# Attention operands in float32r parts with four key groups per 128-row tile, the causal mask moved off TensorE, and a new job order

**Profile.** One profiled execution on the slowest core, in us unless ns is written; L12 is line 12 of the kernel. 1 busy time (PEld: TensorE's weight loads), 2 busy tenths in 40 slices (PEclk: granted clock), 3 DMA queues, 4 the chain that ended last, 5 costly groups with the idle time before them and its releaser, 6 DMA issues. The chain is left out here.

```text
span 1067.8 us, 18775 instructions
## 1 busy us (share of the span) xinstructions
PE 936.2 (88%) x6691; PEld 685.4 (64%) x6691; DVE 740.8 (69%) x1425; ACT 614.1 (58%) x1023; POOL 472.2 (44%) x436
## 2 busy tenths in 40 slices
PE   3998899999943769999989999999699889999996
PEld 2676689998732435555555555554366668889984
DVE  5548677886786887777777887683244693788766
ACT  3555246776523447867666867757455533667653
POOL 2384457767522105161515241000136543776854
PEclk9999899999965699999999999999889999999998
DMA  8151112331500000000000000000033320223117
GB/s 239 40 177 28 45 30 50 95 91 45 158 15 0 1 2 2 2 1 3 2 4 2 2 2 1 3 1 2 11 99 94 104 64 11 54 78 108 41 61 211
DMA packets 79902, 52.85 MB, mean 49 GB/s; under 512 B 13376, under 2 KB 72640, under 8 KB 79808
## 3 DMA queue, kind: packets, MB, share of 16 engines
q1 hardware_dynamic: 73216, 39.68, 12.9%
q0 software_dynamic: 5120, 10.82, 3.7%
q10 hardware_dynamic: 1472, 1.12, 0.4%
HBM read 31.28 MB, written 20.19 MB: 48 GB/s over the span
## 5 line engine op out<-in xcount | busy, mean ns | idle before, releaser
L1408 DVE TENSOR_REDUCE a_negm<-ps 128x1 bf16<-128x384 f32 (+3 forms) x352 | 217.8, 640 | 65.9 <-PE ps L1502 63.4
L516 ACT ACTIVATE silu<-ps 128x512 f32<-128x512 f32 (+1 forms) x256 | 132.8, 519 | 219.1 <-PE ps L950 218.5
L786 DVE TENSOR_TENSOR h<-ps,silu 128x512 f32<-128x512 f32 (+1 forms) x256 | 150.5, 588 | 153.2 <-ACT silu L516 150.4
L1313 ACT ACTIVATE a_pm<-ps 128x1024 f32<-128x1024 f32 x160 | 164.1, 1028 | 77.0 <-PE ps L1523 75.3
L1500 PE MATMUL ps<-a_kt,a_qt 128*128 128x384 bf16 (+3 forms) x512 | 138.2, 313 | 17.5 <-DVE a_negm L1408 15.5
L523 ACT CAST h_hi<-h 128x320 fp32r<-128x320 f32 (+1 forms) x240 | 126.7, 528 | 28.1 <-DVE h L786 28.1
L1521 PE MATMUL ps<-a_qt,a_kt 128*128 128x384 bf16 (+3 forms) x512 | 116.4, 302 | 8.2 <-DMA a_qt<-a_nmt 3.9
L406 POOL TENSOR_TENSOR h_lo<-h,h_hi 128x512 fp32r<-128x512 f32 x58 | 78.5, 1355 | 98.2 <-ACT h_hi L523 98.1
L793 DVE TENSOR_TENSOR h_lo<-h,h_hi 128x320 fp32r<-128x320 f32 (+1 forms) x182 | 115.8, 636 | 0.0
L1500 PEld LDWEIGHTS ps<-a_kt,a_qt 128*128 128x128 bf16 x512 | 51.3, 101 | 95.4 <-DVE a_negm L1408 65.2
L1502 PE MATMUL ps<-mask_qk,ident_b 128*128 128x128 bf16 x512 | 101.1, 226 | 0.0
(11 more groups left out here) (239 smaller groups left out, 2132.1 us busy)
## 6 DMA issues: line engine op xcount, KB each, us to landing
routed_rows<-zero SPq DMA_DIRECT2D x16, 512.0 KB, 5.7
first<-routed_rows SPq DMA_DIRECT2D x20, 256.0 KB, 5.1
xn_rows<-xn SPq DMA_DIRECT2D x16, 256.0 KB, 2.4
wraw<-rg SPq DMA_DIRECT2D x16, 256.0 KB, 3.0
wraw<-ru SPq DMA_DIRECT2D x16, 256.0 KB, 3.6
wraw<-rd SPq DMA_DIRECT2D x16, 256.0 KB, 4.0
wraw<-routed_rows SPq DMA_DIRECT2D x12, 256.0 KB, 4.5
x<-x_in SPq DMA_DIRECT2D x4, 512.0 KB, 9.7
```

The source lines that it names most:

```text
L516: act.activation(s_[:, n % 2, 0:width(n)], ps[:, 2 * (n % 2), 0:width(n)], ACT.Silu).then_inc(S["silu_made"], 1)
L786: dve.tensor_tensor(h_[:, n % SPLITS, 0:w], ps[:, 2 * (n % 2) + 1, 0:w], s_[:, n % 2, 0:w], ALU.mult)\
L1313: act.activation(pm[j % 2][:, c, :], ps[:, bank:bank + 2, :].rearrange("p b c -> p (b c)"), ACT.Exp, scale=SC).then_inc(A["exp_made"], 1)
L1408: dve.tensor_reduce(negm[:, t, h:h + w], src, AX, ALU.max, negate=True).then_inc(A["m_reduced"], 1)
```

**Starting point.**

| | before |
|---|---|
| median of 3 (lowest to highest) | 1070.05 us (1067.91 to 1070.26) |
| profiled execution: own time / span | 1069.62 us / 1067.8 us |
| TensorE busy | 936.2 us (88%) |
| VectorE busy | 740.8 us (69%) |
| ScalarE busy | 614.1 us (58%) |
| GpSimd busy | 472.2 us (44%) |

**Computes.**

```python
def attention(x, w_qkv, w_proj, q_gain):          # 16 heads of 8, 4 key/value heads, 512 positions, 8 batches
    qkv = ternary_linear(x, w_qkv)
    q, k = rms_norm(q), rms_norm(k)
    q, k = apply_rotary_emb(q, cos, sin), apply_rotary_emb(k, cos, sin)
    q = q * q_gain[None, None, :, None]
    scores = einsum('bqhd,bkhd->bhqk', q, repeat(k, 4)) / sqrt(8)
    scores = where(causal, scores, -inf)
    y = einsum('bhqk,bkhd->bqhd', softmax(scores), repeat(v, 4))
    return ternary_linear(rms_norm(y), w_proj)

x = x + 0.5 * ffn(layernorm(x)); x = x + attention(layernorm(x)); x = x + 0.5 * ffn(layernorm(x))
# ffn: 8 experts of which 2 per token (router, capacity 640, hidden size 512), and a shared expert (hidden size 1024)
```

**Modification.**

- Queries and keys are kept as float32r. A query has the same high part twice and a low part (3 x 8 contraction rows), a key its high part, its low part and the high part again; row 24 is the row of the maximum. So 32 rows hold a head, and a 128-row tile holds one head of each of the four key groups. The query operand is transposed in 4 jobs of 4 float32 transposes per batch instead of 4 of 8 bfloat16 ones, the keys in 1 job of 4 instead of 2 of 8.
- The two mask matmuls are gone. VectorE adds the mask while it takes the maximum (tensor_tensor_reduce, one instruction per head and query tile, 512 in all, instead of 352 tensor_reduce), and GpSimd zeroes the masked part of the diagonal tiles of the exponentials (affine_select, 160 in all).
- The maxima are made and placed in halves of 8 heads. The key and query buffers are three instead of two.
- The norm's root is made by ScalarE (logarithm and exponential) with a refinement on GpSimd, in place of GpSimd's power; the rotation and layer normalisation of batches 1 to 7 move from VectorE to GpSimd.
- Jobs have positions on a common axis, each engine with shifts of its own; no loop is left, the order is unrolled.
- In the feed-forward stages, 28 of the 128 units (before: 8) use the unsplit float32 hidden values in the down projection (one float32 matmul in place of three float32r ones, and no high and low parts); the sum of the two routed rows moves from GpSimd to VectorE.

The diff, cut to its core:

```diff
-HS = 64
-NEG_ROW = 32
+RG = 32
+NEG_ROW = 24
 SEG = SHT
 assert SEG == 2 * RT
 BEFORE = 6
 RUN = 8
+ROUTE = 19
+LIST = ROUTE + 19
 UNITS = (CHUNKS + NE) * SEG
 AHEAD = 3
...
-WHOLE = tuple(range(SEG))
+WHOLE = (*range(SEG), *range(ROUTE, LIST + 1), *range(UNITS - SEG, UNITS))
 SPLIT = [n for n in range(UNITS) if n not in WHOLE]
-ROUTE = 19
-LIST = ROUTE + 17
-LOW_POOL = [n for n in SPLIT if n < LIST + 1]
+LOW_POOL = [n for n in SPLIT if n < ROUTE]
 LOW_DVE = [n for n in SPLIT if n not in LOW_POOL]
 FIRST = SEG + 2
...
-                            dve.wait_ge(S["r_summed"], C0 + c + 1)
+                            dve.wait_ge(s_back[c], 32 * (f + 1))
                             xc = x[:, TPB * c:TPB * (c + 1), :]
                             if c < CHUNKS - 1:
                                 dve.wait_ge(S["x_added"], C0 + c + 1)
-                            dve.tensor_tensor(xc, xc, back[c][:, 0], ALU.add).then_inc(S["r_added"], 1)
+                            mine.link(dve.tensor_tensor(xc, xc, back[c][:, 0], ALU.add))
+                            dve.tensor_tensor(xc, xc, back[c][:, 1], ALU.add).then_inc(S["r_added"], 1)
...
-                r_ = [t_(f"r{i}", [P, TPB, HK, HD], BF16) for i in range(3)]
-                qn = t_("qn", [P, TPB, NH, HS], BF16)
-                kn = t_("kn", [P, TPB, NKV, 2, HS], BF16)
-
-                qt = [t_(f"qt{i}", [P, NH // 2, SEQ], BF16) for i in range(2)]
-                kt = [t_(f"kt{i}", [P, 2 * NKV, SEQ], BF16) for i in range(2)]
-                v1 = [t_(f"v1{i}", [P, TPB, NKV, 32]) for i in range(2)]
...
-                nmt = t_("nmt", [NH, SEQ], BF16)
+                qn = t_("qn", [P, TPB, NH, RG], F32R)
+                kn = t_("kn", [P, TPB, NKV, RG], F32R)
+
+
+                qt = [t_(f"qt{i}", [P, REP, SEQ], F32R) for i in range(3)]
+                kt = [t_(f"kt{i}", [P, NKV, SEQ], F32R) for i in range(3)]
+                v1 = [t_(f"v1{i}", [P, TPB, NKV, 32]) for i in range(3)]
...
-                MAX = [(t, h, n, P * (t + 1)) for g in range(GROUPS) for t, n in enumerate((4, 2, 1, 1))
-                       for h in range(REP * g, REP * (g + 1), n)]
...
+                MAX = [(q, h, 1) for q in (3, 2) for h in range(2 * NKV)] + [(1, h, 2) for h in range(0, 2 * NKV, 2)] +\
+                      [(0, h, 4) for h in range(0, 2 * NKV, 4)]
...
-                    [(0, 1, 0), (0, 3, 384), (1, 1, 512), (1, 3, 896)], [(2, 1, 0), (2, 3, 384), (3, 1, 512), (3, 3, 896)],
+                    [(0, 3, 0), (0, 1, 128), (1, 3, 512), (1, 1, 640)], [(2, 3, 0), (2, 1, 128), (3, 3, 512), (3, 1, 640)],
...
+                PREPARE = {
+                    0: [("norm_x",)], 2: [("turn_x",)], 3: [("project", 0)], 4: [("project", 1)], 5: [("keep_v",), ("square",)],
+                    6: [("mean_square",)], 7: [("norm",)], 8: [("rotate", 0), ("rotate", 1)], 9: [("rotate", 2), ("rotate", 3)],
+                    10: [("rotate", 4)], 11: [("high_q", 0), ("high_q", 1), ("stack_k",)], 12: [("low_q",), ("turn_k",)],
+                    13: [("turn_q", 0)], 14: [("turn_q", 1)], 15: [("turn_q", 2)], 18: [("turn_q", 3)],
+                }
+
+                WHEN = {'norm_x': -0.5, 'turn_x': 0.9, 'project': 0.8, 'square': 0.6, 'mean_square': 1.2, 'norm': 0.9, 'rotate': 0.7, 'high_q': 0.4, 'low_q': 1.1, 'stack_k': -0.4, 'turn_k': 0.8, 'turn_q': 0.9, 'keep_v': 2.5, 'place': -0.15, 'maximum': -0.9, 'scores': 0.25, 'values': 0.6, 'keep_o': 0.95, 'turn_y': 1.0, 'turn_out': 1.0, 'add_out': 0.3}
...
+                    for m in range(NALL):
+                        add((m + WHEN["maximum"]) * 2 * NS / NM - LEAD, "maximum", m)
+                    for q in range(SETS * BATCH):
                         for c in range(NS):
-                            slot = [("scores", 0, (j, c))]
-                            if c >= 1:
-                                row, g = (0, j - 1) if j else (-1, GROUPS - 1)
-                                slot.append(("values", row, (g, c - 1)))
-                                if c == NS - 1:
-                                    slot.append(("keep_o", row, (g,)))
...
+                        def rotate_(b, n):
+                            if b > 0:
+                                rotate(pool, mine, b, n)
+
...
+                            mine.link(pool.tensor_copy(kn[:, :, :, 0:HD], rot[:, :, NH:HK, :]))
+                            pool.tensor_copy(kn[:, :, :, 2 * HD:3 * HD], rot[:, :, NH:HK, :])
+                            pool.tensor_tensor(kn[:, :, :, HD:2 * HD], rot[:, :, NH:HK, :], kn[:, :, :, 0:HD], ALU.subtract)\
+                                .then_inc(A["kn_made"], 1)
...
+                        def scores(q, c):
+
+                            pool.wait_ge(A["exp_made"], NS * q + c + 1)
+                            at = pm[q % 2][:, c, :]
+                            if c < 2:
+                                diag, pattern = at.rearrange("p (r q) -> p r q", r=2)[:, :, 0:P], [[0, 2], [1, P]]
+                            elif c == NS - 1:
+                                diag, pattern = at.rearrange("p (r q) -> p r q", r=NKV)[:, :, 0:P], [[0, NKV], [1, P]]
+                            else:
+                                diag, pattern = at.rearrange("p (r k q) -> p r k q", r=2, q=P)[:, :, 0:2, :], [[0, 2], [0, 2], [1, P]]
+                            pool.affine_select(out=diag, in_=diag, pattern=pattern, base=0, channel_multiplier=-1,
+                                               compare_op=ALU.is_ge, fill=0.0).then_inc(A["masked"], 1)
+
+                        def turn_out(b):
...
-                        def turn_q(b, p, i):
-                            act.wait_ge(A["q_turned"], 4 * b + i + 1)
-                            act.copy(qt[p][:, 2 * i:2 * i + 2, :].rearrange("p a c -> p (a c)"), ps_b(BM)).then_inc(A["q_kept"], 1)
...
+                        def norm(b):
+                            act.wait_ge(A["ms_made"], b + 1)
+                            act.activation(ms[:, 0, :], ms[:, 1, :], ACT.Ln).then_inc(A["logs_made"], 1)
+                            act.wait_ge(A["logs_made"], b + 1)
+                            act.activation(ms[:, 2, :], ms[:, 0, :], ACT.Exp, scale=-0.5).then_inc(A["roots_made"], 1)
+
+                        def high_q(b, n):
+
+                            act.wait_ge(A["rotated"], b + 1)
+                            if b > 0:
+                                act.wait_ge(A["q_turned"], SETS * b)
+                            act.copy(qn[:, :, :, n * HD:(n + 1) * HD], rot[:, :, 0:NH, :]).then_inc(A["q_high"], 1)
+
+                        def turn_q(b, i):
+                            act.wait_ge(A["q_turned"], SETS * b + i + 1)
+                            act.copy(qt[b % 3][:, i, :], ps[:, BM, :]).then_inc(A["q_kept"], 1)
+
...
+                        def scores(q, c):
+                            n = NS * q + c
                             act.wait_ge(A["s_made"], n + 1)
-                            if c == 0 and late(g, 2):
-                                act.wait_ge(A["o_made"], g - 1)
-                            bank = 2 * ((NS * j + c) % 2)
-                            act.activation(pm[j % 2][:, c, :], ps[:, bank:bank + 2, :].rearrange("p b c -> p (b c)"),
-                                           ACT.Exp, scale=SC).then_inc(A["exp_made"], 1)
...
-                        def maximum(b, p, n):
-                            t, h, w, keys = MAX[n]
-                            dve.wait_ge(A["m_made"], NM * b + n + 1)
-                            src = ps[:, BX + n % 2, 0:w * keys].rearrange("p (h k) -> p h k", k=keys)
-                            dve.tensor_reduce(negm[:, t, h:h + w], src, AX, ALU.max, negate=True).then_inc(A["m_reduced"], 1)
...
+                        def low_q(b):
+
+                            dve.wait_ge(A["q_high"], 2 * b + 1)
+                            dve.tensor_tensor(qn[:, :, :, 2 * HD:3 * HD], rot[:, :, 0:NH, :], qn[:, :, :, 0:HD], ALU.subtract)\
+                               .then_inc(A["q_low"], 1)
+
+                        def maximum(m):
+                            half, (t, h, w) = m // NM % HALVES, MAX[m % NM]
+                            keys = P * (t + 1)
+                            if m == 0:
+                                dve.wait_ge(A["set_up"], 1)
+                            dve.wait_ge(A["m_made"], m + 1)
+                            for n in range(w):
+                                part = slice(n * keys, (n + 1) * keys)
+                                last = dve.tensor_tensor_reduce(
+                                    out=unread[:, m % 2, part], in0=ps[:, BX + m % 2, part], in1=causal[:, SEQ - keys:SEQ],
+                                    scale=-1.0, scalar=-MASKED, op0=ALU.add, op1=ALU.min, accum_out=negm[:, half, t, h + n:h + n + 1])
+                            last.then_inc(A["m_reduced"], 1)
...
-                                    h = 2 * (2 * i + a)
```

(116 more changed lines are left out.)

459 lines of the change are left out of this document (190 added, 269 removed).

**Effect.** Faster: a run takes 4.1% less time than it did.

The kernel takes 1025.35 us (median of four, 1023.62 to 1027.31) against 1070.15 us before (1067.91 to 1070.47). The ratio is 0.9586, with a 95% interval of 0.956 to 0.9613: 45 us or 4.1% faster. The profiled execution took 1023.69 us, its span is 1021.7 us, 46.1 us less than the 1067.8 us before.

The account below looks back on a forecast made before the run. The prediction took TensorE to bound the attention, with VectorE close behind after the change. From 1070 us it took 30 for the batches, 12 for the start and zero for feed-forward: 1028, stated as 1030 us, 8 in 10 between 1000 and 1060.

Parts of the forecast that it names:

- the three terms of the sum: Whole kernel: 30 us less in the attention's batches, 12 us less at its start, zero in the feed-forward stages.
- The body of the attention: Attention batches: TensorE gains 30 to 40 us, VectorE comes close behind, so eight batches together take 30 us less.
- the base: Attention before the change: eight batches at about 49 us each, with some 25 us of start ahead of them.
- The forecast of 45 us a batch: Attention after the change: batches come at 45 us rather than 49, with VectorE needing 40 per batch.
- The float32r operands: TensorE in the attention: 193 ns weight loads, badly hidden by short matmuls, and float32 query transposes give back 20 to 30 us.
- The forecast of 250 us for the maxima: VectorE in the attention: four widths of maximum at 689, 556, about 423 and 290 ns, times 128, against 221 us before.
- the 320 forecast: VectorE in the attention: about 320 us in all, after losing about 60 us of rotation, splitting and normalising.
- The start of the attention: Ahead of the first scores: half the maxima suffice and VectorE work goes, 12 us less.
- The feed-forward stages: Both feed-forward stages: 40 more unsplit units cost TensorE a little and save waits in routing, zero in sum.
- The way to the other side: Attention: GpSimd's selections and rotations delay values or share VectorE's port, 51 us a batch, 1082 us; chance of slower 0.12.

**Why the prediction came out right, and where it was right by luck.**

The forecast was 1030 us, and 1025.35 us was measured. The direction and the total held, the total by luck: the three terms of the sum were 30, 12 and 0 us, the stretches gave 2.4, 23.6 and 19.0 us, and the errors cancelled.

**The body of the attention: 30 us forecast, 2.4 measured.** The reasoning was that TensorE bounds it, that 1,024 mask matmuls at about 60 ns are 60 us, that 20 to 30 us come back through float32r weight loads, and that VectorE then allows 45 us a batch. Each part had the right sign, but the balance of what was freed and what came back failed, and so did the base: the forecast read the batches before as 49 us each behind a start of some 25 us. In fact the first exponential came 80.8 us behind the end of the previous stage, and the 160 exponentials took 366.0 us, 45.75 a batch. The forecast of 45 us a batch was met (363.6 / 8 = 45.45), but it was no gain. The runs share out the change along one chain: with the masks alone removed from the kernel before, 366.0 fell to 332.1 us (-33.9); the new order, with single maxima on VectorE and rotations on GpSimd, but bfloat16 operands and no selections (VectorE still adds the mask to the maxima), took 340.4 (+8.3); GpSimd's selections brought it to 348.3 (+7.9); the float32r operands to 363.6 (+15.3). The sum is -2.4. In the other order of the last two steps the shares are 19.5 us for the operands and 3.7 for the selections. So the masks were worth 34 us rather than 60, and 31.5 us came back rather than 20 to 30. That the masks gave less than their 60 us fits a second limit close behind TensorE: without them TensorE was busy 266 of 300 us and VectorE 248. Which part of the new order costs the 8.3 us was not separated; one part is that half of the first batch's maxima now lie in the body, which was 1.7 us shorter, within the noise, when they were moved back ahead of it.

**The float32r operands: the size.** Forecast at 20 to 30 us for loads and transposes together; 15.3 us of the body, and 19.1 us of the kernel's time, measured when queries, keys and the row of maxima were kept as bfloat16, their transposes left in float32. So the whole change with bfloat16 operands, whose scores are those of rounded operands, took 1006.25 us. The weight load went from 98 to 189 ns, the 512-column matmul of the maxima from 384 to 463 ns. The loads of the maxima wait 47.8 us from 400 to 700 us for a PSUM bank that VectorE has to empty, which fits their lying open.

**VectorE: a term was missing, and the sum was still too long.** The forecast of 250 us for the maxima, from 689 and 556 ns by slope, is met: 689, 558, 419 and 288 ns times 128 are 250 us (233.1 us of busy time, in which overlap counts once), but an accumulator read of 85 ns follows each of the 512, 43.6 us more. The Trainium skill, "VectorE: DVE Perf Modes", section "Two Vector instructions with no wait between them", says that an op with an accumulator output is two instructions; the trace agrees, with 85 ns for the second. It did not bind: from 400 to 700 us VectorE is busy 221 of 300 us, less than the 229 before, since rotation and splitting left it, and over the whole attention (302.0 to 733.5 us) 294 us, against 329 before and the 320 forecast.

**The start of the attention: 12 us forecast, 23.6 measured.** Both reasons were named, that half the maxima suffice and that the start loses VectorE work; together they were taken at half their size. From the first maximum to the transposes of the maxima it was 35.6 us (351.8 to 387.4) and is 21.0 (331.5 to 352.5), 14.6 less. With all maxima of the first batch put ahead of the scores again, and all else kept, the kernel took 1035.2 us, 9.9 more. The other part is preparation: the first maximum comes 29.5 us into the stage instead of 40.3. The rotation ends equally early in both (20 us in), and from the first transposes of queries or keys to the first maximum it is 9.4 us before and 8.1 after. So this part lies between: 10.5 us before, 1.3 after. Four splitting steps on VectorE and six copies on ScalarE became two copies and one subtraction (before, the last copy ended 6.5 us behind the rotation), and before, TensorE did the second batch's projections (337.96 to 341.8 us) ahead of the first batch's transposes at 342.39 us, where the kernel after does its first maxima first. All this is read from the traces, no run took it alone.

**The feed-forward stages: zero forecast, 19 measured.** This step failed outright. It said that 40 more unsplit units cost TensorE a little and save waits, and called that even. By the code, units 0 to 7, 19 to 38 and 120 to 127 are unsplit, 36 of 128 and not the 28 named with the change, so it is 56 more in the two stages. With only the first eight units unsplit again, and the low parts up to unit 37 back on GpSimd, the kernel took 1044.0 us, 18.6 more, and both stages were as long as before. In the routing stretch TensorE had been waiting (42.1 busy of 50 us from 80 to 130 us, clock 0.89 in a part of it), and it is now busy for all 50. One float32 product in place of three float32r ones costs it little: a unit with it takes 2.26 us (108.94 to 111.20 us), one with the three took 2.21 (137.77 to 139.98 us before). The chain of high part, low part and product is gone just where VectorE is loaded: with routing work, and with the sums at the end of the stage.

**The way to the other side.** Selections on GpSimd that hold up the values, for 51 us a batch, did not come about: without them the kernel takes 1019.7 us, so they hold it up by 5.7 us in all.

The main cause of the measured 45 us is therefore not the masks on TensorE: their 34 us were used up by what came with them (31.5 us). It is work taken out of chains where TensorE stood idle: 19 us in the feed-forward stages (with the units split again the kernel took 18.6 us more) and 24 us at the start of the attention (with half of the maxima moved back ahead it took 9.9 more; the rest is read from the traces), with 2.4 us from the body.

**What to carry to other kernels.**

Before a saving per repetition is multiplied, read the repetition from the trace by two marks of the same job, not as stage time less a guess for the start; here that guess was 25 us where the start took 80. A short matmul that goes from a full engine frees its step only until the next limit is reached, so remove it alone once and see. And count the idle stretches of the bounding engine first: the routing stretch (50 us at 84% busy in the first feed-forward stage, and its like in the second) and the start of the attention (80.8 us at 52%) held most of what was gained, the steady stretch at 94% nearly nothing.

**What was not expected of the hardware.**

- A weight load of 128 x 128 takes 189 ns with float32r operands and 97 ns with bfloat16 ones, in kernels that differ only in this type.
- A 128-column matmul in the scores has a mean duration of 228 ns with float32r operands and 219 ns with bfloat16 ones (400 to 700 us, in the same two kernels): short ones are not dearer by a factor.
- ScalarE loads an activation table twice per batch, 16 times 1283 ns, one before each logarithm and one before each exponential of the norm; the scores' exponential then goes on without a load. In the first batch the exponential starts 1.30 us behind the end of the logarithm. The 16 loads are 20.6 us of ScalarE, which waits 38.3 us for the scores from 400 to 700 us anyway.
